# Two transformer layers on one core: first layer's step positions and first layouts rewritten, last turn of the second layer as a written list, smaller fills

## Chip, core and metric

The kernel runs on one NeuronCore of a Trainium2 chip. The metric is the device time of one execution in microseconds. Before the change three runs took 1046.3, 1046.36 and 1047.8 us; their median is 1046.36.

## What is computed

Input is x of 8 batches x 512 tokens x 128 features. Two layers follow, each an attention part and a feed-forward part, with residual sums and layer norms between them. Cut to what matters:

```python
# layer 0, attention: 16 heads of 8 features, causal, distance bias
q, k, v = split(norm(x) @ w_qkv.T + b_qkv)
scores = q @ k.T / sqrt(8) + where(key <= query, -(query - key), -1e30)
out = softmax(scores) @ v @ w_out.T + b_out
# layer 0, feed-forward: square(relu(x @ Ws1)) @ Ws2, plus routed experts whose weight is trunc(prob)
# layer 1, attention: linear attention on 11 Chebyshev features of clipped q and k
# layer 1, feed-forward: light attention in windows of 128 tokens (8 heads of 64),
# plus heavy attention of 128 routed queries on 256 routed tokens (50 iterations of a routing loop, top-k)
```

## The kernel before, in words

**First layer** (`layer0`). All engines walk one list of steps that `l0_steps` sorts by a position: batch b's steps stand at 48 b plus an offset from `l0_batch`, so the steps of three batches interleave. SP, GpSimd, TensorE, ScalarE and VectorE each take from the list the steps that concern them, in that order; an engine that waits in one step holds everything behind it. For a batch the order is: `norm` in four pieces (VectorE: statistics, two halves of an inverse square root, scaling), `turn` (transposes), `project` 0 and 1 (q and k by feature), `split` (each value as a sum of three bf16 parts), a store of the parts to DRAM (L311), and `lay_out` 0 and 1, which fetch them back so that a head's features stand on partitions as rows of `qS` and `kS`; the six pairs of parts that are multiplied give six groups of 8 rows. SP issues all these transfers; L317 and L320 are a half's 13 copies (8 heads, one copy for each part). Rows that are the same for all batches (positions, ones) are laid at the start, five for each of the two buffers (L285).

Then 44 `max` steps a batch: TensorE multiplies queries by keys (L455) and adds the causal mask (L459), VectorE reduces to the row maximum (L670); three PSUM banks rotate. For four groups of heads `parts` splits the maxima on VectorE (L676 to L679), `minus_max` transposes them on TensorE (L468) and a transfer lays them into `qS` as three more rows. 40 `scores` steps follow: TensorE computes the transposed scores with the maximum subtracted (L479, L483), ScalarE takes the exponential (L558), again in three banks; `weigh` multiplies by the values (L497), `turn_out` transposes (L503) and VectorE divides by the sum (L684, L686); `out_turn` and `out_project` end the batch with a sum on VectorE (L694). One bank, `BANK_M`, serves all small products; its next user waits until the last one was emptied (`EMPTIED`). `later_weights` (position ahead of the first max) transposes the weights of later stages; VectorE copies them out (L618 to L624), then builds factors from beta (L630 to L633). The first max step waits for these copies, all ten fixed rows and the first half's layout. `row_parts`, `gates` and the like are VectorE's statistics for what follows, placed in the last turn.

**Second layer** (`layer1`). `TURN_ORDER` is a list written by hand that all engines follow in each of 8 turns, with the routing loop's steps spread into it; VectorE, among other things, reduces and shifts each window's scores (L1383, L1385), divides by the sum (`weigh`, L1393, L1395), adds the outputs (L1404), copies values (`local_v`, L1338), and copies and scales x (`keep` L1309, `norm` L1298, L1301). The last turn has no next batch to prepare; `last_l1_plan` holds its order: four windows with `scores`, `turned_scores`, `weigh`, `turn_out`, `project_out`, the last `pick` steps of the top-k (VectorE, L1456, L1457) and `place` (L1460 to L1466, then transposes on TensorE, L1172 and L1174, and copies L1469 to L1471). `weigh` n on TensorE (L1145) waits for the exponential n and for VectorE's sum of output n - 1.

**Heavy part** (`heavy`). GpSimd fills the value tiles with ones (L1557), VectorE and TensorE wait for both fills; VectorE's first step is `pick`, which builds selection matrices (L1704, L1705), and TensorE gathers with them (L1578).

## Time and profile before

| what | us |
|---|---|
| median of three runs | 1046.36 |
| the profiled execution, device time | 1047.03 |
| its span in the trace | 1045.3 |
| TensorE busy | 945.7 (90%) |
| VectorE busy | 753.5 (72%) |
| ScalarE busy | 467.3 (45%) |
| GpSimd busy | 45.8 (4%) |
| first max step starts | 41.1 |
| last sum of the first layer starts | 438.1 |
| last turn of the second layer | 833.4 to 881.7 |
| heavy part | 882.2 to 1045.3 |

The span is the traced part of that execution; 1.7 us lie around it. Busy time of TensorE counts a matmul from its issue to the modelled end of its results, so that successive records overlap. In a timeline row the first number is the start and the second the duration from there, a row may merge several instructions (x4), and the bracket is the time for which the engine had been idle and what ended it. PE is TensorE, PEld its weight loads, DVE VectorE, ACT ScalarE, POOL GpSimd, SPq the issue of transfers.

### The profile page before, as it was taken

The page shows a single profiled execution, that of the slowest core. Times are in us where ns is not written, and L with a number is a line of the kernel's source. Part 1 is how long each engine was busy: PE and PEld are TensorE (multiplying, and loading weights), DVE is VectorE, ACT ScalarE, POOL GpSimd, SP SyncE. Part 2 cuts the span into 40 slices and gives each one's busy share as a digit, 9 for nine tenths or more (in the row PEclk, how much of TensorE's full clock was granted, in tenths as well). Part 3 has the DMA queues.
Part 4 walks back from the last instruction along what each step waited for, and adds up shares of the span by engine and source line. Part 5 has one row for each costly group of instructions (what it writes and reads, how often), then busy time and mean ns, then how long its engine had stood idle before and what let it go on. Part 6 is the DMA issues. An engine that isn't in the chain of part 4 may idle for free. (4 is left out here: it accounts for less than half of the span.)

```text
span 1045.3 us, 20843 instructions
## 1 busy us (share of the span) xinstructions
PE 945.7 (90%) x7850; PEld 648.3 (62%) x7850; DVE 753.5 (72%) x2106; ACT 467.3 (45%) x821; POOL 45.8 (4%) x60
## 2 busy tenths in 40 slices
PE   4589999999999999699999999998999885999996
PEld 2345555555655655436776777675676574888885
DVE  5787878788788778686857666687979753565653
ACT  2056675766666666373343525252525210323231
POOL 8000001010100000000000000000000000000000
PEclk9899999999999999899999999999999966999998
DMA  5452313031322220000000000000000000000000
GB/s 134 108 129 49 60 42 74 33 65 42 55 53 59 49 34 3 2 3 2 2 1 2 1 2 1 2 4 1 1 2 1 1 1 1 1 21 11 22 12 20
DMA packets 34932, 28.85 MB, mean 28 GB/s; under 512 B 5264, under 2 KB 33648, under 8 KB 34832
## 3 DMA queue, kind: packets, MB, share of 16 engines
q1 hardware_dynamic: 34832, 27.52, 11.6%
q8 instruction: 63, 1.03, 0.4%
q14 instruction: 37, 0.30, 0.1%
HBM read 18.10 MB, written 8.45 MB: 25 GB/s over the span
## 5 line engine op out<-in xcount | busy, mean ns | idle before, releaser
L670 DVE TENSOR_REDUCE l_mx<-ps 128x1 f32<-128x512 f32 (+3 forms) x352 | 214.1, 637 | 56.9 <-PE ps L459 55.3
L558 ACT ACTIVATE l_PT<-ps 128x512 f32<-128x512 f32 x320 | 184.9, 596 | 106.8 <-PE ps L483 105.5
L455 PE MATMUL ps<-l_kS,l_qS 128*128 128x256 bf16 (+3 forms) x512 | 127.6, 305 | 14.3 <-DVE l_mx L670 8.7
L479 PE MATMUL ps<-l_qS,l_kS 128*128 128x384 bf16 (+3 forms) x512 | 121.3, 299 | 1.7 <-DMA l_qS<-l_mT 1.7
L455 PEld LDWEIGHTS ps<-l_kS,l_qS 128*128 128x128 bf16 x512 | 45.8, 98 | 77.6 <-DVE l_mx L670 44.4
L497 PE MATMUL ps<-l_PT,l_va 128*32 128x512 f32 (+3 forms) x1024 | 88.7, 442 | 0.2 <-ACT l_PT L558 0.2
L459 PE MATMUL ps<-maskb,identb 128*128 128x128 bf16 (+2 forms) x352 | 86.3, 245 | 0.0
L483 PE MATMUL ps<-maskb,identb 128*128 128x256 bf16 (+1 forms) x320 | 80.4, 251 | 0.0
L1145 PEld LDWEIGHTS ps<-l_lv,l_PT 128*128 128x128 f32 x512 | 65.4, 205 | 20.0 <-issue 17.2
L1145 PE MATMUL ps<-l_lv,l_PT 128*128 128x65 f32 x512 | 67.6, 289 | 2.3 <-issue 1.2
L479 PEld LDWEIGHTS ps<-l_qS,l_kS 128*128 128x128 bf16 x512 | 44.1, 99 | 30.8 <-DMA l_qS<-l_mT 2.5
L1249 ACT ACTIVATE l_PT<-ps 128x1024 f32<-128x1024 f32 x32 | 32.7, 1023 | 51.1 <-PE ps L1136 51.0
L1253 ACT COPY l_oT<-ps 128x512 f32<-128x512 f32 x32 | 18.7, 586 | 81.9 <-PE ps L1151 81.9
L1393 DVE RECIPROCAL l_rsum<-ps 128x8 f32<-128x8 f32 x32 | 6.6, 206 | 54.6 <-PE ps L1145 34.5
L1383 DVE TENSOR_REDUCE l_mx<-ps 128x8 f32<-128x1024 f32 x32 | 39.1, 1222 | 8.8 <-PE ps L1128 7.5
L497 PEld LDWEIGHTS ps<-l_PT,l_va 128*32 128x32 f32 x1024 | 23.4, 108 | 32.8 <-issue 30.8
L1157 PE MATMUL ps<-wol,l_oT 128*128 128x128 f32 x256 | 38.6, 297 | 3.4 <-ACT l_oT L1253 3.4
L1136 PE MATMUL ps<-ident,l_below 128*128 128x128 f32 x256 | 35.8, 285 | 6.2 <-DVE l_below L1385 5.7
L1136 PEld LDWEIGHTS ps<-ident,l_below 128*128 128x128 f32 x256 | 30.0, 147 | 17.7 <-DVE l_below L1385 16.8
L1385 DVE TENSOR_TENSOR l_below<-ps,l_mx 128x1024 f32<-128x1024 f32 x32 | 39.2, 1224 | 1.1
L459 PEld LDWEIGHTS ps<-maskb,identb 128*128 128x128 bf16 x352 | 34.9, 99 | 6.8 <-issue 5.4
L1222 ACT COPY l_lk<-ps 128x512 f32<-128x512 f32 x32 | 18.7, 585 | 45.3 <-PE ps L1073 45.1
(291 smaller groups left out, 1832.1 us busy)
## 6 DMA issues: line engine op xcount, KB each, us to landing
by_feature<-l_part SPq DMA_DIRECT2D x16, 384.0 KB, 2.5
l_qS<-by_feature SPq DMA_DIRECT2D x96, 64.0 KB
l_kS<-by_feature SPq DMA_DIRECT2D x96, 64.0 KB
out_dram<-xs SPq DMA_DIRECT2D x8, 256.0 KB, 2.4
xs<-in_L_attn_x_dram SPq DMA_DIRECT2D x2, 256.0 KB, 2.9
l_PT<-in_L_ffn_wkv_heavy_dram SPq DMA_DIRECT2D x1, 512.0 KB, 5.1
l_qS<-l_mT SPq DMA_DIRECT2D x32, 12.0 KB
w<-in_L_ffn_W_dram SPq DMA_DIRECT2D x2, 256.0 KB, 3.4
```

The source lines that it names most:

```text
L455: pe.matmul(ps[:, bank, x * N:(x + 1) * N], lhsT=q[:, h, qt * P:(qt + 1) * P], rhs=k[:, h, 0:N], start=x == 0, stop=False)
L459: pe.matmul(diagonals, lhsT=g.identb[:], rhs=g.maskb[:, 0:1, :].to_broadcast([P, X, P]), start=False, stop=True).then_inc(scored, 1)
L479: pe.matmul(ps[:, bank, c:c + N], lhsT=kS[a][:, h, kt * P:(kt + 1) * P], rhs=qS[a][:, h, kt * P:S], start=c == 0, stop=False)
L483: pe.matmul(diagonals, lhsT=g.identb[:], rhs=g.maskb[:, 1:2, :].to_broadcast([P, len(blocks), P]), start=False, stop=True).then_inc(st_mad ...
L497: ins = pe.matmul(ps[32 * hh:32 * hh + 32, BANK_O, kt * P:S], lhsT=va[a][:, kt, 4 * grp + hh, :], rhs=PT[:, u % PT_SLOTS, c:c + (T - kt) * ...
L558: act.activation(PT[:, n % PT_SLOTS, :], ps[:, BANK_S + (b * N_EXP + n) % SLOTS, :], ACT.Exp).then_inc(exped, 1)
L670: dve.tensor_reduce(mx[:, grp % 2, qt, heads[0]:heads[-1] + 1], ps[:, BANKS_MAX[(b * N_MAX + n) % 3], 0:len(heads) * (qt + 1) * P].rearran ...
L1136: ins = pe.transpose(ps[:, score_banks(i, n) + par, c * P:(c + 1) * P], below[:, par, c, :], g.ident[:])
L1145: ins = pe.matmul(ps[:, 2 + par, c * (HDL + 1):(c + 1) * (HDL + 1)], lhsT=PT[:, par, c * P:(c + 1) * P], rhs=lv[a][:, n, h, :], start=True ...
L1157: ins = pe.matmul(out, lhsT=oT[:, c, :], rhs=g.wol[:, c, :], start=c == 0, stop=c == 3)
L1383: link(dve.tensor_reduce(mx[:], scores, AX.X, ALU.max))
L1385: dve.tensor_tensor(below[:].rearrange("p b c k -> p (b c) k"), scores, mx[:].rearrange("p (h a) -> p h a", a=1).to_broadcast([P, HL, P]), ...
```

## The change

The six groups of rows are ordered so that neighbouring groups are runs of successive parts; q and k features are made with the head as the inner index (the weights are permuted as they are copied, the bias is loaded in eight pieces of 16 partitions), so that one copy carries a run of one to three parts. A layout of 8 heads has 8 copies instead of 13. The first batch's layout is one step that goes out in slices of 4, 4 and 8 heads; its max steps wait for each slice in turn. The second buffer's fixed rows are laid behind it. The first batch's second projection has a PSUM bank of its own. ScalarE instead of VectorE copies the later weights; the factors of beta come after the first scores position. All offsets of the first layer are new (`AT`, `FIRST_AT`, `TAIL_AT`). In the second layer two places of `TURN_ORDER` differ, and the last turn is `LAST_ORDER`. The heavy part's order is written in another form with the same steps; its fills cover only the column of ones, and VectorE does not wait for them.

```diff
-Q_PART = (0, 0, 1, 1, 0, 2)
-K_PART = (0, 1, 0, 1, 2, 0)
-ROW_POS = HD0 * len(Q_PART)
+Q_RUNS = ((0, 3), (0, 2), (0, 1))
+K_RUNS = ((0, 2), (0, 2), (0, 1), (2, 1))
+ROW_POS = HD0 * sum(count for _, count in Q_RUNS)
...
-SCORES_FROM, SCORE_STEP = -0.2, 1.2
-MAX_FROM, MAX_STEP = -18.5, TURN / N_MAX
-PROJECT_AT = (33.8 - 2 * TURN, 45.8 - 2 * TURN)
-
-
-def l0_batch():
-
-    yield from ((u - 2 * TURN, "norm", n) for n, u in enumerate((6.4, 8.2, 10.2, 14.0)))
-    yield 25.3 - 2 * TURN, "turn"
-    for n, u in enumerate(PROJECT_AT):
-        yield u, "project", n
-        yield u + 1.54, "split", n, 0
-        yield u + 5, "split", n, 1
-    yield 36.3 - 2 * TURN, "logits"
-    yield 0.3 - TURN, "hidden"
-    yield 8.5 - TURN, "lay_out", 0
-    yield 20.5 - TURN, "lay_out", 1
-    yield 21.8 - TURN, "v"
+SCORE_STEP, MAX_STEP = 1.2, TURN / N_MAX
+FIRST_HEADS = ((0, 4), (4, 8), (8, H0))
+
+AT = {
+    "norm 0": -104.4, "norm 1": -88.5, "norm 2": -84.4, "norm 3": -71.7, "turn": -68.4, "project 0": -62.9,
+    "split 0 0": -60.76, "split 0 1": -58, "project 1": -49.4, "split 1 0": -47.16, "split 1 1": -43.8,
+    "logits": -56.8, "hidden": -45.5, "lay_out 0": -39.4, "lay_out 1": -29, "v": -26.9, "max": -21.5, "parts": 1.03,
+    "minus_max": 3.29, "scores": 1.88, "weigh": 3.16, "turn_out": 6.04, "out_turn": 58.5, "out_project": 62.5,
+}
+FIRST_AT = {
+    "project 0": -62.2, "split 0 0": -62.1, "project 1": -62, "split 0 1": -61.9, "split 1 0": -61.8, "split 1 1": -61.7,
+    "lay_out 0": None, "lay_out 1": None, "lay_out_first": -39.5, "other_rows": -39.4,
+}
+
+
+def l0_batch(b):
+
+    at = AT if b else {**AT, **FIRST_AT}
+    for name, u in at.items():
+        if u is not None and name not in ("max", "parts", "minus_max", "scores", "weigh", "turn_out"):
+            name, *index = name.split()
+            yield u, name, *(int(n) for n in index)
     for k in range(N_MAX):
-        yield MAX_FROM + k * MAX_STEP, "max", k
+        yield at["max"] + k * MAX_STEP, "max", k
     for grp in range(GROUPS):
-        last = MAX_FROM + ((grp + 1) * len(MAX_UNITS) - 1) * MAX_STEP
-        yield last + 0.3, "parts", grp
-        yield last + 2.92, "minus_max", grp
+        last = at["max"] + ((grp + 1) * len(MAX_UNITS) - 1) * MAX_STEP
+        yield last + at["parts"], "parts", grp
+        yield last + at["minus_max"], "minus_max", grp
     for u in range(N_EXP):
-        yield SCORES_FROM + u * SCORE_STEP, "scores", u
+        yield at["scores"] + u * SCORE_STEP, "scores", u
         if u % N_GRP in QUAD_ENDS:
-            yield SCORES_FROM + (u + 2.01) * SCORE_STEP, "weigh", quad_of(u)
+            yield at["scores"] + u * SCORE_STEP + at["weigh"], "weigh", quad_of(u)
     for grp in range(GROUPS):
-        yield SCORES_FROM + (N_GRP * (grp + 1) + 3.3) * SCORE_STEP, "turn_out", grp
-    yield 9.8 + TURN, "out_turn"
-    yield 12.2 + TURN, "out_project"
+        yield at["scores"] + N_GRP * (grp + 1) * SCORE_STEP + at["turn_out"], "turn_out", grp
+
+
+TAIL_AT = {
+    "row_parts 0": 13, "row_parts 1": 14.5, "row_parts 2": 37, "row_parts 3": 27.5, "row_parts 4": 22,
+    "row_parts 5": 40.5, "row_parts 6": 34, "gates": 32.5, "gate_share": 36, "gate_rows": 35, "row_scales": 42.5,
+    "gate_sum": 40, "gate_flag": 50,
+}
 
 
 def l0_steps():
 
-    steps = [(MAX_FROM - 1, 0, "later_weights"), (0.5, 0, "later_loads")]
-    end = TURN * (B - 1)
-    steps += [(end + 15 + 2.5 * k, k, "row_parts") for k in range(B - 1)]
-    steps += [(end + u, B - 1, name) for u, name in ((31.5, "gates"), (34, "gate_share"), (35, "gate_rows"), (36.5, "row_scales"),
-                                                     (38, "gate_sum"), (42, "gate_flag"))]
-    steps += [(TURN * b + u, b, *step) for b in range(B) for u, *step in l0_batch()]
+    start = AT["max"]
...
+    steps = [(start - 1, 0, "later_weights"), (0.5, 0, "later_loads"), (1.5, 0, "later_factors")]
+    for name, u in TAIL_AT.items():
+        name, *index = name.split()
+        steps.append((TURN * (B - 1) + u, int(index[0]) if index else B - 1, name))
+    steps += [(TURN * b + u, b, *step) for b in range(B) for u, *step in l0_batch(b)]
...
+        LOADS = 1 + len(Q_RUNS) + len(K_RUNS)
...
+        def project_bank(b, n):
+            return BANKS_MAX[0] if (b, n) == (0, 1) else BANK_M
...
-                    (g.bqkv[:], w["L0_attn_b_qkv"].rearrange("(c p) -> p c", p=P)),
+                    *((g.bqkv[HD0 * 2 * d:HD0 * 2 * (d + 1), 0:2], w["L0_attn_b_qkv"][0:2 * P].rearrange("(c h d) -> d h c", h=H0, d=HD0)[d])
+                      for d in range(HD0)),
...
-            for a in range(2):
-                sp.wait_ge((rows_clear, later_rows_clear)[a], 2)
+
+            def lay_fixed(a, landed):
                 for rows, r, kind in [(kS[a], ROW_POS, 0), (qS[a], ROW_POS, 1)] + [(kS[a], ROW_MAX + c, 2) for c in range(3)]:
-                    sp.dma_start(rows[r:r + 1, :, :], fixed[:, kind:kind + 1, :].to_broadcast([1, H0, S])).then_inc(rows_laid, 16)
+                    sp.dma_start(rows[r:r + 1, :, :], fixed[:, kind:kind + 1, :].to_broadcast([1, H0, S])).then_inc(landed, 16)
+
+            def lay_heads(a, heads, landed):
+                sp.dma_start(qS[a][ROW_MAX:ROW_MAX + 3, heads, :], none[:].to_broadcast([3, heads.stop - heads.start, S])).then_inc(landed, 16)
+                for rows, side, runs in ((qS[a], 0, Q_RUNS), (kS[a], 1, K_RUNS)):
+                    r = 0
+                    for c, count in runs:
+                        sp.dma_start(rows[HD0 * r:HD0 * (r + count), heads, :],
+                                     by_feature[side, c:c + count].rearrange("c (d h) s -> (c d) h s", d=HD0)[:, heads, :]).then_inc(landed, 16)
+                        r += count
+
+            sp.wait_ge(rows_clear, 2)
+            lay_fixed(0, rows_laid)
...
+                elif name == "lay_out_first":
+                    sp.wait_ge(stored, upto(0, 32, 32))
+                    for (first, end), landed in zip(FIRST_HEADS, (laid, laid_mid, laid_late)):
+                        lay_heads(a, slice(first, end), landed)
+                elif name == "other_rows":
+                    sp.wait_ge(later_rows_clear, 2)
+                    lay_fixed(1, other_rows_laid)
                 elif name == "lay_out":
                     sp.wait_ge(stored, upto(b, 32, 32))
                     sp.sem_inc(held, 1)
                     sp.wait_ge(st_made, upto(b - 2, N_EXP, N_EXP // 2 * (n + 1)) if b >= 2 else 1)
-                    half, landed = slice(n * H0 // 2, (n + 1) * H0 // 2), laid_late if n else laid
-                    sp.dma_start(qS[a][ROW_MAX:ROW_MAX + 3, half, :], none[:].to_broadcast([3, H0 // 2, S])).then_inc(landed, 16)
-                    for rows, side, parts in ((qS[a], 0, Q_PART), (kS[a], 1, K_PART)):
-                        for r, c in enumerate(parts):
-                            sp.dma_start(rows[HD0 * r:HD0 * r + HD0, half, :],
-                                         by_feature[side, c].rearrange("(h d) s -> d h s", d=HD0)[:, half, :]).then_inc(landed, 16)
+                    lay_heads(a, slice(n * H0 // 2, (n + 1) * H0 // 2), laid_late if n else laid)
...
-                if name in EMPTIED:
+                if name in EMPTIED and (name, b, n) != ("project", 0, 1):
...
-                        pe.wait_ge(rows_laid, 16 * 10)
+                        if b < 2:
+                            pe.wait_ge((rows_laid, other_rows_laid)[b], 16 * 5)
                         pe.wait_ge(laid, upto(b, 16 * LOADS, 16 * LOADS))
+                    if b == 0 and n == len(MAX_UNITS):
+                        pe.wait_ge(laid_mid, 16 * LOADS)
...
-            act.copy(g.wt[:, 0:3, :], ps[:, 0, 0:3 * P]).then_inc(wqkv_made, 1)
+            for c in range(2):
+                act.copy(g.wt[:, c, :].rearrange("p (d h) -> p h d", h=H0),
+                         ps[:, 0, c * P:(c + 1) * P].rearrange("p (h d) -> p h d", h=H0))
+            act.copy(g.wt[:, 2, :], ps[:, 0, 2 * P:3 * P]).then_inc(wqkv_made, 1)
...
+                elif name == "later_weights":
+                    act.wait_ge(w_turned, 1)
+                    act.copy(g.wt[:, 3, :], ps[:, 0, 3 * P:4 * P]).then_inc(moved, 1)
...
+                elif name == "later_factors":
...
-    keys.3 local_q.1 weigh.0 scores.1 turn_out.0 local_q.2 queries.1 local_q.3 keys.4 turned_scores.1 project_out.0
-    queries.2 local_k.1 queries.3 sum_keys.0 weigh.1 scores.2 sum_keys.1 turn_out.1 sum_keys.2 sum_keys.3 queries.4
+    keys.3 local_q.1 weigh.0 scores.1 turn_out.0 local_q.2 queries.1 local_q.3 keys.4 turned_scores.1 queries.2
+    project_out.0 local_k.1 queries.3 sum_keys.0 weigh.1 scores.2 sum_keys.1 turn_out.1 sum_keys.2 sum_keys.3 queries.4
     project_out.1 turned_scores.2 kv.0 local_v.0 kv.1 local_v.1 weigh.2 scores.3 local_v.2 local_k.2 turn_out.2 kv.2
-    local_k.3 turned_scores.3 project_out.2 cheb_out.0 cheb_out.1 cheb_out.2 keep.0 weigh.3 cheb_project.0 cheb_project.1
-    cheb_project.2 local_v.3 turn_out.3 norm.0 cheb_project.3 project_out.3
+    local_k.3 turned_scores.3 project_out.2 cheb_out.0 cheb_out.1 cheb_out.2 weigh.3 keep.0 norm.0 cheb_project.0
+    cheb_project.1 cheb_project.2 local_v.3 turn_out.3 cheb_project.3 project_out.3
...
+LAST_ORDER = """
+    scores.0 scores.1 turned_scores.0 pick weigh.0 pick turned_scores.1 scores.2 turn_out.0 project_out.0 pick weigh.1
+    scores.3 turn_out.1 turned_scores.2 project_out.1 weigh.2 turn_out.2 turned_scores.3 pick place.0 project_out.2
+    weigh.3 turn_out.3 place.1 project_out.3
+""".split()
...
-    order = ["scores 0", "scores 1", "pick", "turned_scores 0", "weigh 0", "turned_scores 1", "scores 2", "turn_out 0", "project_out 0",
-             "pick", "weigh 1", "turned_scores 2", "scores 3", "turn_out 1", "project_out 1", "pick", "pick", "place 0", "weigh 2",
-             "turned_scores 3", "turn_out 2", "project_out 2", "place 1", "weigh 3", "turn_out 3", "project_out 3"]
...
-                pool.memset(v[a][:], 1.0).then_inc(ones_set, 1)
+                pool.memset(v[a][:, :, :, HDL:HDL + 1], 1.0).then_inc(ones_set, 1)
...
-            dve.wait_ge(ones_set, 2)
```

## Rows read from the trace of the kernel before

**Rows 1.** Windows by stage; columns: stretch, length, busy us by engine, granted clock, DMA share, GB/s.
```profile
57.70:389.20 331.50, 318.85 (x2876) 187.24 (x2875) 269.24 (x781) 215.93 (x392) 18.53 (x19) 1.00 0.27 57
...
438.80:833.40 394.60, 371.49 (x3211) 260.16 (x3213) 296.05 (x790) 161.47 (x273) 1.42 (x5) 0.98 0.01 2
833.40:882.20 48.80, 35.39 (x198) 31.03 (x196) 24.69 (x46) 6.43 (x8) 0.00 (x0) 0.64 0.00 1
```

**Rows 2.** Windows, one steady turn of the first layer.
```profile
201.00:249.30 48.30, 46.64 (x422) 27.51 (x418) 39.53 (x117) 31.58 (x59) 2.92 (x3) 1.00 0.24 52
```

**Rows 3.** Groups of lines in such a turn; busy us, mean ns, idle before.
```profile
L670 DVE TENSOR_REDUCE l_mx<-ps 128x1 f32<-128x384 f32 (+3 forms) x45 | 27.4, 635 | 7.2 <-PE ps L459 7.0
L558 ACT ACTIVATE l_PT<-ps 128x512 f32<-128x512 f32 x40 | 23.3, 597 | 13.3 <-PE ps L483 13.1
```

**Rows 4.** Timeline, same kind of turn, VectorE and TensorE; start, duration, idle before in brackets.
```profile
172.27 0.38 PE L468 MATMUL ps<-identb,l_mpart 128*128 128x128 bf16 x4 [0.33 <-DVE l_mpart L679]
...
206.94 0.86 DVE L579 BATCH_NORM_STATS2 l_bn_parts<-xs 128x6 f32<-128x128 f32 x4
...
209.31 0.34 PE L455 MATMUL ps<-l_kS,l_qS 128*128 128x384 bf16 x1 [0.62 <-DVE l_mx L670]
...
211.19 0.38 PE L479 MATMUL ps<-l_qS,l_kS 128*128 128x512 bf16 x1
211.41 0.22 PE L483 MATMUL ps<-maskb,identb 128*128 128x128 bf16 x1
212.10 0.34 PE L455 MATMUL ps<-l_kS,l_qS 128*128 128x384 bf16 x1 [0.47 <-DVE l_mx L670]
```

**Rows 5.** Timeline of the start, all engines.
```profile
3.98 0.37 SPq L272 DMA_DIRECT2D bqkv<-in_L_attn_b_qkv_dram  x1
...
11.48 5.16 SPq L285 DMA_DIRECT2D l_kS<-l_fixed  x1
...
25.24 1.05 SPq L311 DMA_DIRECT2D by_feature<-l_part  x2
...
29.63 0.94 SPq L317 DMA_DIRECT2D l_qS<-l_none  x1
...
37.90 0.41 DVE L624 COPY wvh<-ps 128x256 f32<-128x256 f32 x1
...
41.10 0.59 PE L455 MATMUL ps<-l_kS,l_qS 128*128 128x512 bf16 x1 [5.51 <-DMA l_kS<-by_feature]
```

**Rows 6.** Windows, while the first layouts are on their way.
```profile
34.00:41.00 7.00, 1.59 (x10) 1.35 (x8) 4.97 (x22) 0.00 (x0) 0.02 (x1) 0.81 0.56 105
```

**Rows 7.** Timeline, last turn of the second layer.
```profile
845.76 1.23 DVE L1383 TENSOR_REDUCE l_mx<-ps 128x8 f32<-128x1024 f32 x1 [2.67 <-PE ps L1128]
...
860.15 0.67 DVE L1456 MAX8 l_top<-l_work 8x8 f32<-8x512 f32 x1
...
863.13 0.41 DVE L1460 TENSOR_SCALAR l_raw<-l_work 16x512 f32<-16x512 f32 x1
...
866.93 0.19 DVE L1393 RECIPROCAL l_rsum<-ps 128x8 f32<-128x8 f32 x1
...
871.87 0.29 DVE L1404 TENSOR_TENSOR xs<-ps,xs 128x128 f32<-128x128 f32 x1 [3.96 <-PE ps L1157]
...
872.73 3.68 PE L1145 MATMUL ps<-l_lv,l_PT 128*128 128x65 f32 x16
...
881.45 0.29 DVE L1404 TENSOR_TENSOR xs<-ps,xs 128x128 f32<-128x128 f32 x1 [3.96 <-PE ps L1157]
```

**Rows 8.** Timeline, beginning of the heavy part; the first row is a fill in the second layer.
```profile
440.66 0.21 POOL L1010 MEMSET l_lv<- 128x32 f32 x2 [81.39 <-POOLq L705]
...
882.25 1.87 POOL L1557 MEMSET hv_v<- 128x1040 f32 x2 [438.15 <-POOLq L882]
884.16 0.35 DVE L1704 TENSOR_SCALAR hv_pick<-iota,place 128x256 f32<-128x256 f32 x1 [2.41 <-POOL hv_v L1557]
```

**Rows 9.** Timeline, end of a turn of the second layer, VectorE.
```profile
629.30 0.69 DVE L1338 COPY l_lv<-ps 128x512 f32<-128x512 f32 x1 [2.54 <-PE ps L1076]
```

38 lines of the change are left out of this document (18 added, 20 removed).

## Prediction

> **What bounds the kernel now.** I read the table of windows by stage first [rows 1]. In the joint turns of the first layer TensorE has a matmul in flight for 318.85 of 331.5 us, in the turns of the second layer for 371.49 of 394.6; in the last turn of the second layer it is 35.39 of 48.8 at a mean clock of 0.64 of full speed, so that stage hangs on waits. One steady turn of the first layer [rows 2] lasts 48.3 us: TensorE 46.64, VectorE 39.53, ScalarE 31.58. TensorE bounds it, with 1.66 us in which nothing is in flight. The groups of lines [rows 3] give the unit costs there: a row-maximum reduction 0.635 us (44 a turn), an exponential 0.597 us (40 a turn). The timeline of that turn [rows 4] shows where TensorE stands still: two max units wait 0.62 and 0.47 us for VectorE's reductions while VectorE works through the norm chain that begins at 206.94, and the turning of the maxima waits 0.33 us. What is left of the 1.66 us are two shorter gaps ahead of a turned output and of other maxima. A matmul of 512 columns is recorded with 0.38 us though its successor starts 0.22 us after it [rows 4], so a gap hides about 0.16 us more than it shows: I estimate 1.66 + 5 x 0.16 = 2.5 us of standstill a turn, 1.4 of it on the norm chain. 48.3 - 2.5 = 45.8 us is therefore a floor for this turn at equal work.
>
> The timeline of the start [rows 5] shows the first max unit at 41.10, released by the last landing of the first laid-out half; transfers then run at 105 GB/s with 0.56 of the 16 engines busy [rows 6].
>
> **The change, part by part.** All terms are against the profiled execution, 1047.03 us (span 1045.3); the median of the three runs, 1046.36, is 0.67 lower, and I take that off at the end.
>
> *A, start.* Seven more bias loads go ahead of everything else on SP's queue; the one load of today issues in 0.37 us [rows 5], some 0.43 with the gap to the next, so 7 x 0.43 = 3.0 us later. The first fixed row then starts at 14.5 instead of 11.48; its 5.16 us of issue stay, four more of 0.63 follow, SP is free at 22.2; the other five fixed rows go behind the layouts. Both projections run back to back, since the second has a bank of its own: the second split, which ends just ahead of the first store (25.24) now, ends near 21.5, hidden by SP. Stores at 22.2 and 22.7; now it is 4.4 us from the first store to the first layout (25.24 to 29.63), so layouts begin at 26.6. From there to the first max it is 11.47 us now, and 792 KB (24 + 12 x 64) at 105 GB/s are 7.5 of them; the first slice of four heads is 12 + 96 x 4 = 396 KB, 3.8 us, so 26.6 + 4.0 + 3.8 = 34.4 instead of 41.10: **-6.7 us**. What would be late next are the later weights: their copies end at 38.3 on VectorE now; on ScalarE, which is free there, behind the transposes that follow the shorter front, I get 33. Bounds: the queue stall shrinks or doubles partly, -9 to -4.
>
> That 0.56 of the engines were busy while every copy had 8 rows is the row's reading. The Trainium skill (DMA: Bandwidth & Descriptors, the section on why a DMA increments its semaphore by 16) says that a copy runs on the largest number of engines up to 16 that divides the slow dimension of both sides: 8 for 8 rows, 16 for 16, 12 for 24; the trace agrees for 8 rows with its 0.56. By that rule the fullest engine of the slice carries 8 rows of 4 KB, 2.4 us instead of 3.8 at an unchanged rate of each engine, and the sum would end 1.4 us lower.
>
> *B, ramp.* The first scores unit now stands behind 22 max units instead of 17, and the max stream stays five units further ahead until the end. Five pairs done apart cost at least 0.635 + 0.597 each [rows 3] against 48.3/44 = 1.10 together: 5 x 0.13 = 0.7. If the fill is lost whole it is 5 x 0.64 = 3.2. The factors of beta (between 38.3 and 41.10 now, at most 2.8 us of VectorE) move into the ramp: 0 to 2.8. I take **+1.5**, range 0 to +5; scores covers the factors.
>
> *C, steady turns.* The units of the plan are nearly microseconds (48 for 48.3). Now norm's four pieces stand at 6.4, 8.2, 10.2 and 14 of a turn, and between 2.8 and 16.7 VectorE has, beside 13 reductions (8.3 us), a split, two output turns, two part chains, the whole norm and an output sum, 10.7 us: 19.0 us of work in 14. That is the run that TensorE waits on [rows 4]. Afterwards the pieces stand at 39.6, 7.5, 11.6 and 24.3. I counted every extra by its place again: between 0.8 and 16 there are 7.8 + 9.5 = 17.3 in 15.2, between 35.2 and 44 there are 5.0 + 5.1 = 10.1 in 8.8. An excess of 1.3 to 2.1 us is what three PSUM banks of the max ring can hide (two units, 2.2 us). The part chain keeps its place behind the last max of its group, but its transposes on TensorE fall behind one more max unit, which covers 0.33 us; output turns come 4.1 units behind their last weighing instead of 2.8. Of 2.5 us I take two thirds, 1.7 a turn, over six turns (57.7 to 346): **-10**. Ceiling 6 x 2.5 = -15; the other end is a loss, +4, if new bunches cost 0.7 a turn more than the old. VectorE's row statistics in the last turn are spread in the same way; inside the range.
>
> *D, last turn of the second layer* [rows 7]. Now the division of window 2 starts at 866.93 behind two picks (from 860.15) and the placing (863.13 to 867.0), though TensorE had finished weighing near 862.4; the following output, sum (871.87) and weighing (872.73) wait in line, and the sum of window 3 comes at 881.45. In the new list the division stands right behind output 1's sum, ends near 863.4, and one pick (1.4) and the placing (3.9) follow it; behind them waits output 2's sum, 868.6, and for that sum weighing 3: 868.7 instead of 872.73. The moved pick between two scores fits a VectorE idle time of 2.67 us. **-4.2**. If the clock stays at 2.4 GHz in the tail instead of falling to 1.2, weighing 3 (3.68) and the products behind it halve, another -2.9; if the pick ahead of scores delays window 2, it is -2.
>
> *E, heavy part* [rows 8]. VectorE's first pick waits until 884.16 for two fills of 1.87 us that begin at 882.25. It waits no longer; the fills shrink from 1040 to 16 elements a partition, and two fills of 32 elements took 0.21 us elsewhere, so TensorE's own wait for them is over before the picks are. **-1.8**, at most -2.1 (VectorE cannot begin before the last sum), at least -1. The heavy order itself is the same list.
>
> *F, other turns of the second layer.* Output 0's sum goes behind one product on VectorE (0.7 us), keep and norm (0.4 + 1.3 us) go behind the last division, into the 2.54 us for which VectorE waits there [rows 9]. TensorE's list is unchanged. If that cover were gone, 7 x 0.2 us. **0**, range -1 to +1.5.
>
> Sum: -6.7 + 1.5 - 10 - 4.2 - 1.8 = -21.2; 1047.03 - 21.2 - 0.67 = **1025 us**.
>
> **Rivals.**
> 1. *The places are neutral*: TensorE's 2.5 us a turn stay in another place (C = 0). For it: VectorE's 39.5 us a turn do not shrink, and bunches remain at 0.8 to 16. Against: the shown gaps lie exactly on the norm chain. 1046.4 - 11.2 = 1035. Chance 0.20.
> 2. *Everything lands*: C at its ceiling, D with the full clock: 1025 - 5 - 2.9 = 1017. For it: the gaps are few and named. Chance 0.14.
> 3. *The first layouts are not what gates*: the change then does not do what it says. The later weights' copies (38.3 now) come little sooner because their transposes wait for replicated weights behind VectorE's second norm; A is -2.8 and the sum 1029. Chance 0.08.
> 4. *Slower*: in every turn split (0.68), part chain (0.8), logits (0.2) and the first norm piece (1.5) stand between 38 and 40, 3.2 us in one piece. If the max ring is empty there, TensorE loses all of it: 7 x 3.2 = +22 in place of -10: 1046.4 - 11.2 + 22 = 1057. It decides from 1.6 us a turn on (11.2 / 7). Against it: the ring let an excess of 5.0 us cost only 1.4 us in the old order. Chance 0.04.
>
> **Numbers.** Forecast 0.52, rivals 0.20, 0.14, 0.08, 0.04; 0.02 for parts that cancel to within 0.2% (2.1 us, about what a measurement can tell from no change). Faster 0.94, same 0.02, slower 0.04. The range takes in rivals 1 to 3 and the bounds of A: from rival 2 with A at -9 (1017 - 2.3, so 1014 rounded down) to rival 1 with A at -5 (1035 + 1.7, 1037).
>
> **What would show it.** Right: first max unit near 34; turn-to-turn distance of the first layer near 46.6 with no max unit waiting behind the norm chain; the division of window 2 ahead of the placing; the first heavy pick within 0.5 us of the last layer's end. Wrong: a first max after 38 (then A), turns of 48 or more with waits at VectorE's split and norm pieces (C), weighing 3 still 3 us behind output 2's sum (D).

## The result and the profile after

The changed kernel takes **1013.89 us** (median of four runs, 1008.52 to 1018.5) beside 1046.95 of the kernel before on the same chip: ratio 0.9682, 95% interval 0.9631 to 0.9732. The forecast was 1025, its range began at 1014: the gain was under-estimated by 11 us. The profiled execution is the fastest of the four, 1008.52 us (span 1006.8); of its 38.5 us less than the profiled execution of before, some 5 are therefore not there at the median.

I read both traces by the same marks: the first row-maximum reduction, the first exponential of each batch (their distance is a turn), the last sum of a stage.

| stretch, us | before | after | difference | forecast |
|---|---|---|---|---|
| start to first reduction | 41.9 | 33.5 | -8.4 | A -6.7 |
| to first exponential (ramp) | 15.8 | 19.2 | +3.4 | B +1.5 |
| seven distances of the first layer | 331.4 | 317.7 | -13.7 | C -10 |
| last batch, first exponential to last sum | 48.9 | 44.8 | -4.1 | none |
| second layer but the last turn | 395.3 | 392.2 | -3.1 | F 0 |
| its last turn | 48.1 | 37.0 | -11.1 | D -4.2 |
| heavy part | 163.9 | 162.3 | -1.6 | E -1.8 |

The windows of the changed kernel answer to [rows 1, 2]: joint turns of the first layer, turns of the second, its last turn, the heavy part, and one steady turn of the first layer (columns as there).
```profile
52.70:328.10 275.40, 268.58 (x2452) 164.70 (x2474) 238.56 (x706) 183.76 (x342) 17.56 (x18) 0.99 0.32 60
415.30:757.80 342.50, 321.96 (x2800) 226.06 (x2801) 255.92 (x703) 141.59 (x241) 1.42 (x5) 0.99 0.01 2
...
807.40:844.50 37.10, 26.64 (x200) 23.79 (x196) 24.19 (x46) 6.44 (x8) 0.00 (x0) 0.84 0.00 1
844.50:1006.80 162.30, 147.46 (x1080) 127.94 (x1080) 89.69 (x201) 44.16 (x80) 0.17 (x2) 0.95 0.05 14
...
164.00:209.80 45.80, 45.16 (x416) 27.87 (x420) 39.61 (x117) 30.71 (x58) 2.93 (x3) 1.00 0.31 55
```
The steady turn is 45.8 us, the floor that the forecast named, with 0.64 us in which TensorE has nothing in flight (1.66 before). Even these 0.64 are four gaps in which the record of a matmul is missing: L510 has 60 records in this turn and 64 in after_beside's of the same length, which has no gap. VectorE's work is the same, 39.61 us; what changed is its waiting, by the groups of lines of that turn [rows 3]:
```profile
L706 DVE TENSOR_REDUCE l_mx<-ps 128x1 f32<-128x384 f32 (+3 forms) x44 | 26.6, 636 | 3.4 <-PE ps L490 2.8
L602 ACT ACTIVATE l_PT<-ps 128x512 f32<-128x512 f32 x41 | 22.9, 591 | 13.5 <-PE ps L514 13.2
```
The reductions cost 636 ns as before, but they wait 3.4 us a turn and not 7.2. The timeline shows start, a Chebyshev product of the second layer's seventh turn, the last turn and the first heavy picks [rows 5, 7, 8]:
```profile
3.97 3.60 SPq L286 DMA_DIRECT2D bqkv<-in_L_attn_b_qkv_dram  x8
...
14.62 4.79 SPq L299 DMA_DIRECT2D l_kS<-l_fixed  x1
...
22.05 1.05 SPq L337 DMA_DIRECT2D by_feature<-l_part  x2
26.89 0.94 SPq L302 DMA_DIRECT2D l_qS<-l_none  x1
...
32.46 0.44 ACT L583 COPY wvh<-ps 128x256 f32<-128x256 f32 x1
...
32.95 0.39 PE L486 MATMUL ps<-l_kS,l_qS 128*128 128x512 bf16 x1 [2.34 <-ACT wvh L583]
...
795.12 3.33 PE L1144 MATMUL ps<-l_tq,l_kvd 32*32 32x512 f32 x88 [2.17 <-issue]
...
830.58 0.21 DVE L1433 RECIPROCAL l_rsum<-ps 128x8 f32<-128x8 f32 x1 [2.15 <-PE ps L1185]
...
831.50 0.67 DVE L1496 MAX8 l_top<-l_work 8x8 f32<-8x512 f32 x1
...
832.98 0.41 DVE L1500 TENSOR_SCALAR l_raw<-l_work 16x512 f32<-16x512 f32 x1
...
836.79 0.27 DVE L1444 TENSOR_TENSOR xs<-ps,xs 128x128 f32<-128x128 f32 x1
837.21 1.97 PE L1185 MATMUL ps<-l_lv,l_PT 128*128 128x65 f32 x16 [3.08 <-DVE xs L1444]
...
844.46 0.29 DVE L1444 TENSOR_TENSOR xs<-ps,xs 128x128 f32<-128x128 f32 x1 [1.36 <-PE ps L1197]
845.26 0.17 POOL L1599 MEMSET hv_v<- 128x16 f32 x2 [423.96 <-POOLq L922]
845.46 0.35 DVE L1745 TENSOR_SCALAR hv_pick<-iota,place 128x256 f32<-128x256 f32 x1 [0.71 <-SPq L1583]
```
The start keeps to the working of A up to its last step: fixed rows at 14.62, stores at 22.05, layouts at 26.89. The last copy of the later weights ends at 32.90 and lets the first max unit go. In the last turn the division of window 2 (830.58) stands ahead of the placing (832.98), and weighing 3 (837.21) still waits 3.08 us for output 2's sum (836.79).

### The profile page after: what moved, and what is told of

Same layout as the page of the kernel before. It is cut to its first block and busy times, and to the rows that moved or that the text cites. A ratio compares the mean times of both kernels' runs of the same rounds, so it can differ in the third digit from the quotient of the medians.

```text
span 1006.8 us, 20739 instructions
## 1 busy us (share of the span) xinstructions
PE 922.8 (92%) x7817; PEld 642.4 (64%) x7850; DVE 753.8 (75%) x2099; ACT 462.9 (46%) x830; POOL 43.9 (4%) x60
## 3 DMA queue, kind: packets, MB, share of 16 engines
q1 hardware_dynamic: 24055, 27.52, 13.7%
## 5 line engine op out<-in xcount | busy, mean ns | idle before, releaser
L602 ACT ACTIVATE l_PT<-ps 128x512 f32<-128x512 f32 x320 | 178.6, 591 | 95.4 <-PE ps L514 93.2
L486 PE MATMUL ps<-l_kS,l_qS 128*128 128x512 bf16 (+1 forms) x511 | 129.0, 305 | 4.2 <-ACT wvh L583 2.3
L510 PE MATMUL ps<-l_qS,l_kS 128*128 128x128 bf16 (+3 forms) x480 | 110.0, 296 | 0.3
L486 PEld LDWEIGHTS ps<-l_kS,l_qS 128*128 128x128 bf16 x512 | 48.3, 100 | 54.8 <-issue 26.2
L1185 PEld LDWEIGHTS ps<-l_lv,l_PT 128*128 128x128 f32 x512 | 62.2, 196 | 23.6 <-issue 20.0
L1185 PE MATMUL ps<-l_lv,l_PT 128*128 128x65 f32 x512 | 64.1, 280 | 6.3 <-DVE xs L1444 5.1
L510 PEld LDWEIGHTS ps<-l_qS,l_kS 128*128 128x128 bf16 x512 | 44.6, 98 | 37.5 <-issue 15.6
L1176 PE MATMUL ps<-ident,l_below 128*128 128x128 f32 x256 | 34.8, 280 | 5.8 <-DVE l_below L1425 5.6
L1262 ACT COPY l_lk<-ps 128x512 f32<-128x512 f32 x32 | 18.8, 587 | 45.3 <-PE ps L1113 45.1
L514 PEld LDWEIGHTS ps<-maskb,identb 128*128 128x128 bf16 x320 | 31.5, 98 | 11.7 <-issue 2.7
L1197 PE MATMUL ps<-wol,l_oT 128*128 128x128 f32 x256 | 36.7, 288 | 1.3 <-ACT l_oT L1293 1.3
```

Source lines behind the costliest of these rows:

```text
L486: pe.matmul(ps[:, bank, x * N:(x + 1) * N], lhsT=q[:, h, qt * P:(qt + 1) * P], rhs=k[:, h, 0:N], start=x == 0, stop=False)
L510: pe.matmul(ps[:, bank, c:c + N], lhsT=kS[a][:, h, kt * P:(kt + 1) * P], rhs=qS[a][:, h, kt * P:S], start=c == 0, stop=False)
L514: pe.matmul(diagonals, lhsT=g.identb[:], rhs=g.maskb[:, 1:2, :].to_broadcast([P, len(blocks), P]), start=False, stop=True).then_inc(st_mad ...
L602: act.activation(PT[:, n % PT_SLOTS, :], ps[:, BANK_S + (b * N_EXP + n) % SLOTS, :], ACT.Exp).then_inc(exped, 1)
L1176: ins = pe.transpose(ps[:, score_banks(i, n) + par, c * P:(c + 1) * P], below[:, par, c, :], g.ident[:])
L1185: ins = pe.matmul(ps[:, 2 + par, c * (HDL + 1):(c + 1) * (HDL + 1)], lhsT=PT[:, par, c * P:(c + 1) * P], rhs=lv[a][:, n, h, :], start=True ...
```

## Experiments

Ratios are against the kernel before on the same chip. The marks of all profiled executions, in us ("ramp": first reduction to first exponential; "last batch" as above):

| kernel | first reduction | ramp | steady turn | last batch | last turn, 2nd layer | heavy |
|---|---|---|---|---|---|---|
| before | 41.9 | 15.8 | 48.3 | 48.9 | 48.1 | 163.9 |
| after | 33.5 | 19.2 | 45.8 | 44.8 | 37.0 | 162.3 |
| after_again | 34.3 | 20.0 | 45.8 | 44.5 | 39.9 | 167.0 |
| after_beside | 33.9 | 20.2 | 45.8 | 44.4 | 43.9 | 167.0 |
| layout_back | 43.2 | 18.9 | 45.8 | 45.1 | 37.0 | 162.4 |
| half_wait | 38.6 | 19.2 | 45.8 | 45.2 | 37.1 | 162.3 |
| norm_back | 35.6 | 17.4 | 48.5 | 45.2 | 37.0 | 162.4 |
| parts_back | 35.9 | 18.9 | 45.9 | 45.5 | 36.9 | 167.0 |
| outs_back | 34.6 | 20.0 | 47.7 | 45.5 | 43.9 | 164.7 |
| lead_back | 36.7 | 17.2 | 61.3 | 47.3 | 37.1 | 162.4 |
| lead_clean | 36.7 | 16.7 | 52.1 | 47.9 | 37.0 | 162.3 |
| norm_only | 43.2 | 17.5 | 48.8 | 48.2 | 42.5 | 168.7 |
| norm_parts | 41.5 | 17.5 | 48.5 | 49.0 | 43.9 | 162.8 |
| norm_lead | 43.0 | 20.1 | 50.2 | 45.7 | 43.9 | 162.8 |
| units_too | 43.5 | 19.4 | 48.6 | 44.2 | 42.4 | 168.6 |
| last_only | 41.4 | 15.8 | 48.5 | 47.3 | 43.9 | 168.0 |
| last_back | 34.8 | 19.0 | 45.8 | 45.1 | 42.7 | 166.4 |
| warm | 34.7 | 19.2 | 45.8 | 45.1 | 34.4 | 166.1 |
| warm_more | 35.6 | 18.7 | 45.8 | 45.1 | 35.9 | 160.1 |
| warm_ends | 35.3 | 20.2 | 45.8 | 43.6 | 34.4 | 160.1 |

**The changed kernel again**, twice, no edit.

> The changed kernel once more. Theory (stalls and clock): the first layer ends near 415 us in every execution, because its turns are all work (45.8 us); what spreads the four times from 1008.5 to 1018.5 us is the granted clock of TensorE in the waits of the second layer, above all its last turn (37 us there where 2.4 GHz was granted, up to 47 us where it was not), so time and mean granted clock move together, about 0.7 us for each 0.001. Rival (the spread comes from transfers in the first layer): the end of the first layer moves by several us between executions while the last turn stays at 37 us.

> The changed kernel, unchanged, as the measure for the other kernels on this chip. First-layer turns of 45.8 us, last sum of the first layer near 416 us; the second layer's last turn between 37 and 40 us, the heavy part between 162 and 167 us, and the time between 1008 and 1024 us by how long the clock stays at its lower level in these two stages.

1015.06 us (1011.31 to 1023.71), 0.9724 [0.9684, 0.9764], and 1018.52 (1012.5 to 1022.6), 0.9731 [0.9695, 0.9768]. The first layer repeats: its last sum comes at 415.3, 416.4 and 416.3 us. The last turn (37.0, 39.9, 43.9) and the heavy part (162.3 or 167.0) do not. The same list stands in all three. Over the fourteen executions of the changed kernel time and mean granted clock (1.00 is 2.4 GHz, 0.50 is 1.2 GHz) move together, from 1008.52 us at 0.976 to 1023.71 at 0.957.

**The start.** First the old halves:
```diff
-    "lay_out 0": None, "lay_out 1": None, "lay_out_first": -39.5, "other_rows": -39.4,
+    "lay_out 0": -39.5, "lay_out 1": -39.45, "other_rows": -39.4,
```

> The changed kernel with the first batch laid out in two halves of eight copies, as the later batches are, instead of three slices. Theory: 792 KB instead of 396 KB stand ahead of the first max unit; at the rate of the longer copies that is 2 to 4 us: first max reduction at 36 to 37.5 us instead of 33.5, and the time 2 to 4 us longer. Rival (the copies of the later weights gate the first max unit, not the layout): first max unit at 33.5 us all the same.

1020.3 us (1019.25 to 1025.32), 0.9782 [0.9742, 0.9821]. The first max unit starts at 42.41, after 12.22 us of standstill, later than in the kernel before (41.10): by the first reduction the slices are worth 9 us, where I had expected less than half of that (8.3 of it are left at the last sum of the first layer, 424.8 beside after_again's 416.4, and 5 in the medians, 1020.3 beside 1015.06). Then eight heads again, but in slices:
```diff
-                    if b == 0 and n == len(MAX_UNITS):
+                    if b == 0 and n == 0:
                         pe.wait_ge(laid_mid, 16 * LOADS)
```

> The changed kernel, with the wait for the second slice of the first batch's layouts moved from the twelfth max unit to the first one. So the first max unit waits for eight heads again, as with two halves, but these come as two slices of four heads, in packets of 4 KB. Theory (with halves, the first reduction at 43.2 us is late because packets of 8 KB take 1084 ns each where those of 4 KB take 232 ns, and only a little because of the eight heads): the first reduction comes at 35.8 to 37 us, as the last 4 KB packet ends at 35.8 us in the changed kernel's trace. Rival (what counts is that eight heads are waited for): it comes at 41 to 43 us.

Its one run took 1016.49 us; the first max unit starts at 37.83 behind 7.62 us of standstill, between the two expectations. From the first layout to the first max unit it is 6.1 us for a slice (26.89 to 32.95), 10.1 for two slices (27.76 to 37.83), 13.9 for the half in long copies (28.47 to 42.41) and 11.5 for the half in short ones, before (29.63 to 41.10). So 4 us come from waiting for four heads and not eight, and 4 from the form of the copies. The DMA view of stretches in which nearly only layouts move, of the kernel before (34 to 38 us, packets of 1 KB):
```profile
DMA packets 419, 0.39 MB, mean 98 GB/s; under 512 B 45, under 2 KB 418, under 8 KB 418
q1 hardware_dynamic: 418, 0.38, 55.5%
```
of the changed kernel (29.0 to 31.6 us, 4 KB: four heads in a row):
```profile
DMA packets 174, 0.37 MB, mean 143 GB/s; under 512 B 84, under 2 KB 84, under 8 KB 173
q1 hardware_dynamic: 173, 0.36, 50.4%
```
and of layout_back (33 to 36.3 us, 8 KB: eight heads in a row):
```profile
DMA packets 81, 0.33 MB, mean 99 GB/s; under 512 B 41, under 2 KB 41, under 8 KB 41
q1 hardware_dynamic: 81, 0.33, 100.5%
```
The last number is the share of the 16 engines. At 4 KB half of them move 143 GB/s, at 8 KB all of them move 99, at 1 KB 55% of them 98: per byte the long packets cost the engines 2.9 times as much (100.5/99 against 50.4/143). Where 8 KB packets keep only half of the engines busy (layout_back, 43 to 46 us, 0.52), they still move 105 GB/s, 1.4 times as much per byte; so the share counts waiting too, and the firmer figure is the rate. Merging rows helped at four heads and hurt at eight; other lengths were not tried. The later batches still fetch eight heads in a row: the DMA share of a steady turn rose from 0.24 to 0.31, at 52 and 55 GB/s.

**The steady turn.** One group of places at a time goes back in the changed kernel:
```diff
# norm_back
-    "norm 0": -104.4, "norm 1": -88.5, "norm 2": -84.4, "norm 3": -71.7
+    "norm 0": -89.6, "norm 1": -87.8, "norm 2": -85.8, "norm 3": -82
# parts_back
-    "parts": 1.03, "minus_max": 3.29
+    "parts": 0.3, "minus_max": 2.92
# outs_back
-    "weigh": 3.16, "turn_out": 6.04, "out_turn": 58.5, "out_project": 62.5
+    "weigh": 2.41, "turn_out": 3.96, "out_turn": 57.8, "out_project": 60.2
```

> The changed kernel with the four pieces of the first layer's norm at their old places, close together. Theory: the two waits behind the norm chain return, 1.1 to 1.4 us a turn: turns of 46.9 to 47.2 us and a time 7 to 9 us above the changed kernel. Rival (it is the longer lead of the max stream over the scores that hides the waits): turns stay at 45.8 us.

> The changed kernel with the old places of the maxima's split and turn behind a group's last max unit (0.3 and 2.92 and not 1.03 and 3.29 ticks). Theory (the later places are needed beside the spread norm pieces): a wait of 1 to 2 us before the turned maxima comes back in each first-layer turn, turns of 46.8 to 48.5 us, time 6 to 16 us above the changed kernel's. Rival (with the longer lead these places don't matter): turns of 45.8 us, no difference in the time.

> The changed kernel with the old places, counted from the scores, of the weighing (2.41 and not 3.16 ticks), the turned outputs (3.96 and not 6.04) and the last projection (57.8 and 60.2, not 58.5 and 62.5). Theory (the division on VectorE, which stands in the list with the turned outputs, comes too early for TensorE in the old places, and the max units queue behind it): turns of 47 to 48.5 us, time 8 to 16 us above the changed kernel's. Rival (these places don't matter): turns of 45.8 to 46 us, no difference.

norm_back: 1030.2 us (1028.14 to 1034.12), 0.9877 [0.9839, 0.9914], turn 48.5. parts_back: 1018.82 (1017.36 to 1019.97), 0.9763 [0.9734, 0.9792], 45.9: the theory about these places falls. outs_back: 1027.46 (1022.42 to 1034.35), 0.9851 [0.9804, 0.9899], 47.7. The timeline of norm_back shows how the bunch costs TensorE a stop:
```profile
203.39 0.86 DVE L623 BATCH_NORM_STATS2 l_bn_parts<-xs 128x6 f32<-128x128 f32 x4
...
206.17 0.55 DVE L706 TENSOR_REDUCE l_mx<-ps 128x1 f32<-128x384 f32 x1
...
206.64 0.16 DVE L54 TENSOR_SCALAR l_rstd<-l_rstd 128x4 int32<-128x4 int32 x1
...
208.22 1.02 DVE L706 TENSOR_REDUCE l_mx<-ps 128x1 f32<-128x384 f32 x2
...
208.83 0.39 PE L486 MATMUL ps<-l_kS,l_qS 128*128 128x256 bf16 x2 [1.15 <-DVE l_mx L706]
```
Between two reductions VectorE works through small operations of the inverse deviation from 206.64 to 208.2; the max unit that needs the freed bank stands 1.15 us, and at 216.42 the turned maxima stand another 1.07 us behind VectorE's output sum (L730). In outs_back a turn of 47.7 us has only five short gaps, 0.63 us in all, four of them ahead of the turned outputs (L534). The weight loads show more of its waiting (total us, times, longest; 170 to 216.5 us):
```profile
PEld ps L486 <- DVE l_mx L706: 4.8, 10, 0.8
...
PEld ps L534 <- ACT l_mT L598: 1.8, 4, 0.5
```
and in the changed kernel (164 to 209.8 us), where no wait of L534 is listed:
```profile
PEld ps L486 <- DVE l_mx L706: 1.1, 2, 0.8
```
So the max units wait for VectorE as the theory says, and the turned outputs for ScalarE, which it had not named; how the 1.9 us a turn divide between the two is not shown. Then the other direction, the places put into the kernel before, one group more each time:
```diff
# norm_only
-    yield from ((u - 2 * TURN, "norm", n) for n, u in enumerate((6.4, 8.2, 10.2, 14.0)))
+    yield from ((u, "norm", n) for n, u in enumerate((-104.4, -88.5, -84.4, -71.7)))
# norm_parts: norm_only and
-        yield last + 0.3, "parts", grp
-        yield last + 2.92, "minus_max", grp
+        yield last + 1.03, "parts", grp
+        yield last + 3.29, "minus_max", grp
# norm_lead: norm_only and
-MAX_FROM, MAX_STEP = -18.5, TURN / N_MAX
+MAX_FROM, MAX_STEP = -23.6, TURN / N_MAX
# units_too: norm_parts and
-SCORES_FROM, SCORE_STEP = -0.2, 1.2
-MAX_FROM, MAX_STEP = -18.5, TURN / N_MAX
+SCORES_FROM, SCORE_STEP = 1.88, 1.2
+MAX_FROM, MAX_STEP = -21.5, TURN / N_MAX
...
```
(units_too also has the outputs' places of the change.)

> The kernel before with the four places of the norm pieces of the changed one (-104.4, -88.5, -84.4, -71.7 where -89.6, -87.8, -85.8 and -82 stood), nothing else. Theory (the bunch of norm pieces costs 2.5 to 2.7 us in each steady turn, whatever the other places are): first-layer turns fall from 48.3 to 45.8 us, the time by 13 to 16 us. Rival (the norm pieces and the other new places of the change only help together, as the max units, the minus_max layouts and the scores still wait as before): turns of 46.5 to 48 us, the time falls by 2 to 9 us.

> The kernel before with the changed kernel's norm places, and with its later places of the split of the maxima (1.03 and not 0.3 ticks behind a group's last max unit) and of their turn on TensorE (3.29 and not 2.92). Theory (in the run with the norm places alone the turn stayed at 48.8 us because a new wait of 1.9 us before the turned maxima took the place of the waits behind the bunch; the later places give that chain its time): no wait of over 1 us before the turned maxima, first-layer turns of 45.8 to 46.8 us, time 9 to 15 us below the kernel before. Rival (the longer lead of the max units is needed too): turns of 47.5 us or more, time within 5 us of the kernel before.

> The kernel before with the changed kernel's norm places and with its lead, the max units listed 5.1 ticks earlier (-23.6 and not -18.5), the places of the maxima's split and turn behind them unchanged. Theory (the wait before the turned maxima comes from their places behind the last max unit, not from the lead): that wait stays, turns of 47.5 us or more. Rival (what the norm places need is the longer lead): turns of 45.8 to 46.5 us, time 9 to 15 us below the kernel before.

> The kernel before with the changed kernel's norm places, its places of the max units (-21.5), of the scores (1.88), of what follows on both (split and turn of the maxima, weighing, turned outputs, projection of the outputs), but with the old places of the steps ahead of them (turn, project, split, logits, hidden, layouts, v), the old first batch and the old second layer. Theory (the turn is won by norm pieces, max units and outputs together, each being behind another on VectorE's queue): first-layer turns of 45.8 to 46.5 us, time 9 to 15 us below the kernel before. Rival (the front steps' new places belong to it as well): turns of 47.5 us or more.

None gains: 1.0034 [1.0012, 1.0056], 1.0016 [0.9992, 1.004], 1.0125 [1.0094, 1.0156], 1.0013 [0.9988, 1.0037], with turns of 48.8, 48.5, 50.2 and 48.6 us. Each time another wait is last. In norm_only the turned maxima:
```profile
199.17 0.38 PE L468 MATMUL ps<-identb,l_mpart 128*128 128x128 bf16 x4 [1.71 <-DVE l_mpart L679]
```
and in units_too the turning of the normed rows, whose old place (-70.7) is now only one tick behind the last norm piece (-71.7), while the change has it at -68.4:
```profile
180.68 0.63 PE L405 MATMUL ps<-ident,l_xn 128*128 128x128 f32 x4 [1.29 <-DVE l_xn L639]
```
So the norm pieces are needed for the gain and not enough for it, and the outputs' places are needed too (outs_back). units_too leaves the places ahead of the max units and the new form of the layout copies as the missing part; which of them it is, the turning alone or more, was not tried and stays open.

**The lead.** The max units 5.1 ticks later, so that 17 and not 22 stand ahead of the scores; lead_clean also moves the later batches' layouts:
```diff
# lead_back, and the first line of lead_clean
-    "max": -21.5
+    "max": -16.4
# lead_clean
-    "lay_out 0": -39.4, "lay_out 1": -29
+    "lay_out 0": -38, "lay_out 1": -26.1
```

> The changed kernel, with the max units listed 5.1 ticks later, so that about 17 of them and not 22 stand ahead of a batch's first scores, as in the kernel before; all other new places stay. Theory (the longer lead costs the ramp 3.4 us and is part of what brought the turn from 48.3 to 45.8 us): first reduction stays at 33.5 to 34.5 us, first exponential 15.8 us behind it (near 50), first-layer turns 46.1 to 46.6 us, so the time is within 1.5 us of the changed kernel's. Rival 1 (the lead has no part in the turn, which is won by the norm pieces alone): turns stay at 45.8 us, the ramp gets shorter, and the time is about 3 us less than the changed kernel's. Rival 2 (the ramp's length is not set by the lead): the first exponential stays 19 us behind the first reduction.

> The changed kernel with the max units listed 5.1 ticks later, as in the run whose first-layer turns took 61 us, but with the later batches' layouts moved as well (from 8.6 and 19.0 to 10.0 and 21.9 within the turn), so that on SP's queue each layout stands behind the same minus_max transfer as in the changed kernel. Theory (those 61 us came from the minus_max transfers, 12 KB each, being issued behind a whole half of the layouts, whose 8 KB packets keep the queues): turns fall back to 45.8 to 47 us, and the first exponential comes 16 us behind the first reduction, so the time is within 4 us of the changed kernel's. Rival (with a lead of 17 units the scores have to wait for the minus_max chain itself): turns of 50 us or more, and a time over 1040 us.

lead_back: 1123.08 us (1119.83 to 1127.0), 1.0797 [1.0758, 1.0836], turns of 61.3. None of my expectations held 110 us. Its timeline has the cause:
```profile
184.84 1.46 SPq L306 DMA_DIRECT2D l_kS<-by_feature  x4
...
186.85 0.72 SPq L332 DMA_DIRECT2D l_qS<-l_mT  x1
...
197.32 0.31 PE L514 MATMUL ps<-maskb,identb 128*128 128x128 bf16 x1 [7.42 <-DMA l_qS<-l_mT]
```
The shift took two of a turn's four transfers of the maxima past a layout step on SP's queue. Here one is issued right behind a half's copies, with the next half following at 187.70, and the scores wait 7.42 us for its 12 KB; there are six such waits of 7.4 to 8.7 us and one of 10.1, 58.6 us in all. With the layouts moved behind these transfers again (lead_clean) the time is 1053.73 us (1049.92 to 1062.81), 1.0116 [1.0067, 1.0166], the turn 52.1: SP's sequence was 9.2 of the 15.5 us, and 6.3 remain, where the turned maxima wait 0.7 to 1.2 us behind other work on VectorE and ScalarE. Both of its theories fell short, and a lead of 17 units isn't the old kernel's arrangement again, as all other places are made for 22. What both kernels do show is the lead's other price: the ramp falls to 16.7 and 17.2 us, but the last batch takes 47.9 and 47.3. In the kernel before, norm_lead against norm_only has it with the sign turned: ramp +2.7, last batch -2.5.

**The last turn of the second layer.** The new list in the kernel before (last_only), the old one in the changed kernel (last_back), with the lists of the diff.

> The kernel before with only the new list for the last turn of the second layer. Theory: the order alone is worth 4 us (weighing of window 3 no longer behind two picks, the placing and their sums), and what the clock adds on top varies between executions; 1036 to 1043 us, last turn 37 to 44 us. Rival (the gain of the last turn was the clock alone): last turn near 48 us wherever the clock falls as before, 1046 us.

> The changed kernel with the old order of the second layer's last turn. Theory (the new order takes 4.2 us off the turn at one clock, and up to 7 us more where the clock keeps up): the last turn takes 43 to 48 us where the changed kernel's took 37.0 and 39.9, all stages ahead of it are as in the changed kernel, and the time is 4 to 11 us above the changed kernel's. Rival (the order is worth nothing, the turn's length is set by the clock that is granted): 37 to 40 us, no difference in the time.

last_only: 1042.39 us (1038.94 to 1048.75), 0.9984 [0.9958, 1.0009], turn 43.9, no change that this can tell from none (its interval allows 4.4 us less at most). last_back: 1020.94 (1019.89 to 1021.9), 0.9804 [0.9777, 0.9832], turn 42.7 where two other kernels of that comparison with the new list had 37.1. Over all kernels the old list takes 42.4 to 48.1 us and the new one 36.9 to 43.9. At the same mean clock (0.65 and 0.66) the old list took 48.1 us (before) and the new one 43.9 (last_only, after_beside): there the order is worth 4.2 us. At 0.75 it is 2.8 (last_back 42.7, after_again 39.9), best against best 5.5, where the clocks differ (0.74 and 0.79). Either list can lose 6 to 7 us more. In the time of the whole kernel its worth stays open: at most 4.4 us by last_only, but by its ratio, measured on another chip, last_back is 8 to 13 us above the changed kernel.

**The clock.** If that loss is the clock's, work that keeps TensorE going should remove it. The kernels are the changed one with small matmuls that nothing reads, put where TensorE stands still:
```diff
+WARM_UP = {('turned_scores', 0): 12, ('weigh', 0): 7, ('turn_out', 2): 6, ('weigh', 3): 20, ('turn_out', 3): 6}
...
+                    for _ in range(WARM_UP.get((name, n), 0) if i == B - 1 else 0):
+                        pe.matmul(ps[:, 7, 256:512], lhsT=g.identb[:], rhs=g.maskb[:, 0:1, :].to_broadcast([P, 2, P]),
+                                  start=True, stop=True)
```
with 20 more ahead of the first gather; warm_more adds 13 ahead of `cheb_out.0` of each other turn and `WARM_HEAVY = {("turned_scores", 0): 11, ("turned_scores", 1): 8, ("turn_out", 0): 4, ("project_out", 0): 3, ("scatter", 0): 2}` in the last heavy turn; warm_ends is warm_more without the 13.

> The changed kernel plus 71 small bf16 matmuls of TensorE (128x128 by 256 columns, about 0.11 us each at the full clock) into an unused part of a PSUM bank, which nothing reads: 12 ahead of the first turned scores of the second layer's last turn, 7 and 20 ahead of the first and last weighing, 6 ahead of each of the last two turned outputs, and 20 ahead of the heavy part's first gather, all where TensorE stands still for 1.1 to 3.1 us. Theory (the clock falls to 1.2 GHz behind these standstills, and what differs between runs of the changed kernel is how long it stays there): no slow stretch from 806 to 853 us, or a shorter one than 13.7 us, the last turn takes 33 to 36 us, the heavy part's start 2 us less, and the time is 3 to 6 us below the changed kernel's with a smaller spread. Rival 1 (such matmuls don't hold the clock, they only delay the work behind them): last turn 37 to 41 us, time the same or up to 4 us more.

> The kernel with the 71 unread matmuls, and more of them: 13 ahead of the first cheb_out product in each of the second layer's turns but the last, where TensorE stands for 2.2 us, and in the heavy part's last turn 11 and 8 ahead of its two turned scores (1.7 and 1.3 us), 4, 3 and 2 ahead of the three steps behind them. Theory (what is left of the spread is the clock at the heavy part's end and in single second-layer turns): no slow stretch of over 7 us behind 700 us, second-layer turns 4 and 6 at 52.2 and 49.6 us and not 53.8 and 51.1, last turn 34.4 us, heavy part 160 to 163 us, time 1002 to 1007 us and 6 to 12 us below the changed kernel's on the same chip. Rival (the clock falls there anyhow): second-layer turns longer by the added 1.4 us or less, heavy part 165 to 168 us, time within 3 us of the changed kernel's.

> The changed kernel with the unread matmuls in the second layer's last turn, ahead of the first gather and in the heavy part's last turn, but without those ahead of the first cheb_out product in the other second-layer turns, which made turns 0 to 3 longer by 0.4 to 1.3 us each. Theory (the clock at these two ends makes up nearly all of the spread): second-layer turns as in the changed kernel, last turn 34 to 36 us, heavy part 160 to 162 us, time 1006 to 1010 us. Rival (without the matmuls in the turns the clock falls at turns 4 and 6 as well): these two at 53.8 and 51.1 us, time 1009 to 1013 us, no better than with them.

warm: 1010.18 us (1007.67 to 1014.17), 0.9699 [0.967, 0.9727]. warm_more: 1011.02 (1008.79 to 1011.28; I had expected 1002 to 1007), 0.9669 [0.9645, 0.9693], beside the unchanged kernel's 1018.52 and [0.9695, 0.9768] on that chip. warm_ends: **1008.05** (1005.47 to 1009.52), 0.9655 [0.9629, 0.9681], the best of all, though it was not run beside the changed kernel. With the 13 in the turns the fifth and seventh took 52.2 and 49.6 us, their shorter form, which the changed kernel's first profiled execution has without them; turns one to four grew by up to 1.3 us each. The windows of after_beside (last turn, heavy part, its last 25.8 us):
```profile
810.00:853.90 43.90, 33.52 (x198) 30.20 (x196) 24.23 (x45) 6.45 (x8) 0.00 (x0) 0.66 0.00 1
853.90:1020.90 167.00, 152.06 (x1080) 132.33 (x1080) 89.76 (x201) 44.17 (x80) 0.17 (x2) 0.92 0.05 13
995.10:1020.90 25.80, 16.95 (x86) 14.96 (x84) 8.38 (x19) 2.90 (x4) 0.00 (x0) 0.62 0.07 20
```
and of warm_ends:
```profile
811.00:845.40 34.40, 29.14 (x251) 25.55 (x247) 24.15 (x46) 6.43 (x8) 0.00 (x0) 0.95 0.00 1
845.40:1005.40 160.00, 148.47 (x1108) 128.37 (x1108) 89.74 (x201) 44.11 (x80) 0.17 (x2) 0.99 0.05 14
979.60:1005.40 25.80, 20.34 (x151) 16.50 (x150) 10.52 (x23) 4.82 (x8) 0.00 (x0) 1.00 0.07 21
```
The granted clock goes from 0.66 to 0.95, 0.92 to 0.99 and 0.62 to 1.00, and both stretches get shorter with the same useful work in them. That the clock makes the spread of these stages is shown; the spread of the runs falls from 10 us (after_beside) to 4 (warm_ends) and 2.5 (warm_more).

## Why the forecast was right and wrong

The direction and most of the places were right, the sum was 11 us short of the median. The step that failed is the size of its terms: C took two thirds of a standstill that went whole (3.7 us), and two gains were put at nothing, the earlier end of the last batch (4.1) and the clock in D and F (6.9 and 2 in the profiled execution, which has some 5 us more than the median shows). How far off the sum came out is partly chance: the median lies 0.1 us under the range, and those of the two repeats, 1015.06 and 1018.52, inside it. Step by step:

**A, start (-8.4 for -6.7).** The queue's working held within 0.3 us down to the layouts; in eight other executions with this start they go out at 27.2 to 28.8, and the first reduction comes at 33.9 to 35.9 and not 33.5. The failed step is the rate: I moved the slice at the 105 GB/s of the old copies [rows 6], 3.8 us, but its 4 KB packets moved at 143 GB/s, and it took 6.1 us from the first layout to the first max unit where I had 7.8; the other eight have 5.9 to 6.3. The Trainium skill (DMA: Bandwidth & Descriptors, the section on why a DMA increments its semaphore by 16) led to 33.0; the trace has 32.95, though there the weights' copy lets the unit go, near to what rival 3 feared, and not the transfer. In the other eight it starts at 33.1 to 35.1 and the transfer does, so that meeting 33.0 is luck; from the first layout on, though, the estimate by that rule, 6.4 us, is nearer to the 6.1 than my 7.8. The same page (SWDGE vs HWDGE vs iDMA) prefers packets of 4096 bytes at most, for the descriptors that GpSimd builds; the transfers here are issued by SP, and the trace agrees for them too: 8 KB packets took the engines 1.4 to 2.9 times as much per byte.

**B, ramp (+3.4 for +1.5).** The mechanism held, the size was near the lost-fill bound of 3.2. What I left out is that a longer lead is given back: in the last batch fewer max units are left to pair, and it ends 4.1 us sooner. norm_lead, lead_back and lead_clean show both ends together: by these the lead is 2 to 3.5 us of the 4.1, and the rest is not traced to a step. At the two ends together the lead costs about nothing.

**C, steady turns (-13.7 for -10).** I added up single waits and took two thirds of the standstill, 1.7 us a turn; all 2.5 went, so the turn stands on the floor of 45.8 that I had worked out and given to rival 2. The estimate of that floor, 1.66 us shown and 0.16 more behind each of five gaps, held. The wait behind the norm chain was real, but its price was wrong: bunched norm pieces cost 2.7 us a turn in the new list (norm_back), not the 1.1 to 1.4 of the shown gaps, and spread ones alone gain nothing in the old (norm_only). A gap's length is not its worth: taken away alone, another wait becomes last; put back alone, it costs the whole gain. The outputs' places, which I had listed without a price, are worth 1.9 (outs_back). The one place term that I could price, the maxima's turn one unit later (0.33), is worth 0.1 (parts_back).

**D, last turn (-11.1 for -4.2).** The shape was as forecast: division ahead of the placing, weighing 3 right behind output 2's sum, 29.8 us into the turn and not 39.4. At one clock the order is worth the forecast 4.2 us (48.1 and 43.9 at 0.65 and 0.66), though 2.8 at 0.75. The other 6.9 go with the clock, which I had as an option of -2.9 on the last weighing and the products behind it; it differs between executions by 6 to 7 us in this turn alone, and the two profiled executions that I compared stood far apart in it (0.64 and 0.84 granted).

**E, heavy part (-1.6 for -1.8)** as worked out: the first pick starts 0.71 us behind the last sum and not 2.41, behind two fills of 1.87 us, which is 1.7. That the whole part agrees as well is luck, as in one list it takes 162.3 or 167.0 us. **F (-3.1 for 0):** 2 us of it are in the fifth and seventh turn (53.3 and 50.5 us before, 52.2 and 49.6 after), and they are no edit's: the same Chebyshev product is recorded with 3.33 us in some executions and 4.76 in others of the unchanged list (after_beside, whose turns read 52.2 and 51.1). The other 1.0 us is in the first stretch (97.0 to 96.0), which reads 96.0 to 96.8 in executions of the changed list and 96.3 to 97.1 in those of the old, so that little of it is shown to be the change's.

Of the rivals, the second (everything lands, 1017) came nearest; the first and the fourth are refuted by the turn itself, the third by layout_back, where the first max unit waits 12.22 us for the layouts.

## What to carry to other kernels

A wait found in a trace gives the place of a loss, not its size, and short gaps can stand for more than their length (0.63 us for 1.9 in outs_back): read the waits of the weight loads too, price a set of moved steps by the floor of the stage, and test each by taking it back in the new list as well as putting it into the old. Where a stage's mean clock is far under full speed, compare several executions before an edit is credited, and try a few unread matmuls in the standstills. Before rows are merged into longer packets, measure the engines' share per byte at two lengths.

## What the hardware showed that I had not expected

The same program meets the same standstill with two outcomes. Ahead of the Chebyshev product of the seventh turn TensorE stands 2.17 us in the changed kernel's profiled execution and 2.18 us in this one (timeline of after_beside):
```profile
796.24 4.76 PE L1144 MATMUL ps<-l_tq,l_kvd 32*32 32x512 f32 x88 [2.18 <-issue]
```
3.33 us the one time, at a granted clock of 1.00, and 4.76 the other, with a fall to 1.2 GHz (0.65 in the mean). In the 19 profiled executions without the 13 matmuls the fifth and seventh turn have 38 such standstills, and behind 22 of them the product is the longer one; it is never so behind the standstills of up to 1.0 us in the other turns. So the same standstill of 2.2 us can cost the clock or not, and which it will be is not to be read from the program. The other surprise is how dear a place on SP's queue can be: 12 KB issued 2 us behind a half's copies in 8 KB packets held the scores for 7.42 us, and the moved step cost more than the whole change gains. And packets of 8 KB kept all engines busy at 99 GB/s, where packets of 4 KB moved 143 GB/s with half of them.
